# Attention's keys and queries: one transfer per term, queries issued by ScalarE, own rows gathered later

**Profile.** The page is one execution under the profiler, slowest core; times in us unless marked ns, Lnnn a source line. Parts: engine busy times, 40 slices in busy tenths (PEclk is TensorE's granted clock), DMA queues, the critical chain, the costliest instruction groups (busy, mean ns, idle before and its releaser), DMA issues. The chain is left out here.

```text
span 1728.8 us, 22880 instructions; the slowest of 8 cores (1715.7 to 1728.8 us)
## 1 busy us (share of the span) xinstructions
PE 1290.1 (75%) x8380; PEld 503.4 (29%) x8380; DVE 1359.3 (79%) x1706; ACT 1013.1 (59%) x1731; POOL 872.2 (50%) x435
## 2 busy tenths in 40 slices
PE   5467676767777777767866455367799999996996
PEld 2122232322332322222322123212233333323664
DVE  3698998998998998998998995175689888871113
ACT  3667568668668668678577454204577777774220
POOL 3377787887887888888878884410000000000000
PEclk9696796996987987988978668657899999998998
DMA  3131332332242241321422331376300111000000
GB/s 81 39 83 54 62 86 63 74 104 75 63 103 82 73 108 60 112 85 45 122 62 73 99 91 50 102 175 163 118 28 29 38 37 32 25 1 1 1 0 12
DMA packets 71364, 117.07 MB, mean 68 GB/s; under 512 B 7997, under 2 KB 48325, under 8 KB 69717
## 3 DMA queue, kind: packets, MB, share of 16 engines
q1 hardware_dynamic: 70677, 114.05, 24.1%
q0 software_dynamic: 576, 1.57, 0.4%
HBM read 94.89 MB, written 20.71 MB: 67 GB/s over the span
## 5 line engine op out<-in xcount | busy, mean ns | idle before, releaser
L632 DVE TENSOR_TENSOR_SCAN mamba_hs<-m_bank,mamba_carry,mamba_dBx 128x512 f32<-128x512 f32 x512 | 621.4, 1261 | 26.3 <-issue 22.0
L509 POOL TENSOR_TENSOR mamba_hc<-mamba_hs,mamba_c_rows 128x2048 f32<-128x2048 f32 x127 | 587.6, 4626 | 86.7 <-DVE mamba_hs L632 54.9
L878 ACT ACTIVATE m_bank<-mamba_delta,mamba_a_neg 128x512 f32<-128x512 f32 x512 | 352.2, 690 | 288.0 <-DVE mamba_hs L632 285.7
L1483 ACT ACTIVATE attention_probs<-attention_bank 128x512 f32<-128x512 f32 x512 | 268.3, 602 | 179.6 <-PE attention_bank L1572 179.5
L618 DVE TENSOR_TENSOR mamba_dBx<-m_bank,mamba_dx 128x1536 f32<-128x1536 f32 (+1 forms) x128 | 247.3, 1932 | 21.1 <-PE m_bank L1113 20.9
L1135 PE MATMUL m_bank<-mamba_hc,mamba_ident 32*32 32x512 f32 x4096 | 172.8, 706 | 82.5 <-POOL mamba_hc L509 79.3
L1581 PE MATMUL attention_bank<-attention_kst,attention_qst 96*128 96x512 bf16 x512 | 206.6, 407 | 37.0 <-DMA attention_qst<-q_scratch 35.8
L1572 PE MATMUL attention_bank<-attention_qst,attention_kst 99*128 99x512 bf16 x512 | 194.9, 389 | 24.1 <-DMA attention_kst<-k_scratch 20.7
L1454 POOL COPY attention_vh<-attention_vtok 128x512 f32<-128x512 f32 x16 | 9.8, 612 | 390.7 <-PE attention_bank L1595 355.0
L1512 DVE TENSOR_REDUCE attention_mx<-attention_bank 128x1 f32<-128x512 f32 x256 | 160.4, 683 | 43.4 <-PE attention_bank L1581 43.4
L1512 DVE TENSOR_REDUCE attention_mx_early<-attention_bank 128x1 f32<-128x512 f32 x256 | 163.1, 683 | 33.6 <-PE attention_bank L1581 30.0
(11 more groups left out here) (194 smaller groups left out, 1532.9 us busy)
## 6 DMA issues: line engine op xcount, KB each, us to landing
mamba_c_rows<-rows_scratch SPq DMA_DIRECT2D x64, 512.0 KB, 4.6
mamba_b_rows<-rows_scratch SPq DMA_DIRECT2D x80, 256.0 KB, 5.9
k_scratch<-mamba_k_parts SPq DMA_DIRECT2D x48, 128.0 KB, 6.2
attention_kst<-k_scratch SPq DMA_DIRECT2D x16, 384.0 KB
mamba_xin<-in_x SPq DMA_DIRECT2D x8, 512.0 KB, 6.9
src_scratch<-mamba_srcc SPq DMA_DIRECT2D x8, 512.0 KB, 2.9
v_scratch<-mamba_xn SPq DMA_DIRECT2D x8, 512.0 KB, 6.0
attention_kst<-k_scratch SPq DMA_DIRECT2D x16, 256.0 KB
```

The source lines that it names most:

```text
L509: nc.gpsimd.tensor_tensor(hc[:, u % 2, :, :], hs[:, u % 2, :, :], c_rows[:, n % C_SLOTS, u % C_GROUP:u % C_GROUP + 1, :].broadcast_to((P, ...
L632: nc.vector.tensor_tensor_scan(hs[:, u % 2, ct, :], bank[:, DA_BANKS[n % 2], :], dBx[:, u % 2, ct, :], carry[:, u % NS, ct:ct + 1], ALU.mu ...
L878: nc.scalar.activation(bank[:, DA_BANKS[n % 2], :], delta[:, c % 2, ct, :], ACT.Exp, scale=a_neg[:, ct, s:s + 1]).then_inc(dA_ready, 1)
L1483: nc.scalar.activation(probs[:, n // 2 % NP, n % 2, :], bank[:, SCORES + n % RING, :], ACT.Exp, scale=float(HD) ** -0.5).then_inc(exp_done, 1)
```

**Old kernel.**

| | before |
|---|---|
| median of 3 runs | 1728.26 us (1727.58 to 1733.06) |
| profiled execution | 1730.55 us |
| its span, slowest core | 1728.8 us (cores: 1715.7 to 1728.8) |
| attention begins | about 1108 us |
| PE busy (matmul) | 1290.1 us, 75% of the span |
| DVE busy | 1359.3 us, 79% |
| ACT busy | 1013.1 us, 59% |
| POOL busy | 872.2 us, 50% |
| PE in 1105 to 1135 us / 1135 to 1190 us | 2.62 us / 37.63 us busy, granted clock 0.50 / 0.53 |
| PE in 1300 to 1400 us | 99.87 us busy, granted clock 1.00 |

**Task.**

```python
x = x + _layernorm(mamba(_layernorm(x)))        # x: 1 x 4096 x 256
src = _layernorm(x)
# the feed-forward layer: attention over all 4096 tokens, then 8 experts, top 2
q = (src @ Wq + bq).reshape(B, T, 16, 16)       # 16 heads of 16
k = (src @ Wk + bk).reshape(B, T, 16, 16)
v = (src @ Wv + bv).reshape(B, T, 16, 16)
scores = einsum('bqhd,bkhd->bhqk', q, k) * 16 ** -0.5
out = einsum('bhqk,bkhd->bqhd', softmax(scores), v).reshape(B, T, 256) @ Wo + bo
y = _ln(src + out)
x = x + _layernorm(_ln(y + moe(y)))
```

**Change tried.** A head's keys were loaded by three transfers, which took 3, 2 and 1 terms; they are now loaded by six of 16 rows (128 KB) each. The first head's queries go from three transfers, two of them with a broadcast, to six. All query transfers move from SyncE's program to the start of ScalarE's. The own rows (eight indirect DMAs of GpSimd) are gathered after the value copy with `h == 4`, not at the start. The bytes are the same, and the number of signals waited for follows.

```diff
-QUERY_GROUPS = tuple((QUERY_PARTS.index(n), n, QUERY_PARTS.count(n)) for n in range(SPLITS))
-KEY_GROUPS = tuple((first, KEY_PARTS[first], count) for first, _, count in QUERY_GROUPS)
+OWN_ROWS_HEAD = 4
...
-            engine.wait_ge(k_in[h % KEY_SLOTS], 16 * len(KEY_GROUPS) * (h // KEY_SLOTS + 1))
+            engine.wait_ge(k_in[h % KEY_SLOTS], 16 * TERMS * (h // KEY_SLOTS + 1))
...
             def load_keys(h):
-                for first, n0, count in KEY_GROUPS:
-                    sp.dma_start(kst[first * HD:(first + count) * HD, h % KEY_SLOTS * T:(h % KEY_SLOTS + 1) * T],
-                                 scr.k[n0:n0 + count, h * HD:(h + 1) * HD, :]).then_inc(k_in[h % KEY_SLOTS], 16)
+                for i, n in enumerate(KEY_PARTS):
+                    sp.dma_start(kst[i * HD:(i + 1) * HD, h % KEY_SLOTS * T:(h % KEY_SLOTS + 1) * T],
+                                 scr.k[n, h * HD:(h + 1) * HD, :]).then_inc(k_in[h % KEY_SLOTS], 16)
             load_keys(0)
-            for first, n, count in QUERY_GROUPS:
-                sp.dma_start(qst[first * HD:(first + count) * HD, 0:CH],
-                             scr.q[n:n + 1, 0:HD, :].broadcast_to((count, HD, CH))).then_inc(q_in, 16)
             load_keys(1)
-            for i, n in enumerate(QUERY_PARTS):
-                sp.dma_start(qst[i * HD:(i + 1) * HD, CH:].rearrange("r (h t) -> r h t", t=CH),
-                             scr.q[n, HD:, :].rearrange("(h r) t -> r h t", r=HD)).then_inc(q_more_in, 16)
             sp.dma_start(vtok[:, :, :], scr.v.rearrange("(t p) d -> p t d", p=P)).then_inc(v_in, 16)
...
         def _(pool):
...
-            pool.wait_ge(rows_in, 16)
-            for dst, src in ((own.src, scr.src), (own.x1, scr.x1)):
-                for t in range(TT):
-                    nc.gpsimd.indirect_dma_start(...)
...
                 nc.gpsimd.tensor_copy(vh[:, h % 2, :, 0:HD], vtok[:, :, h * HD:(h + 1) * HD]).then_inc(vh_ready, 1)
+                if h == OWN_ROWS_HEAD:
+                    pool.wait_ge(rows_in, 16)
+                    for dst, src in ((own.src, scr.src), (own.x1, scr.x1)):
+                        for t in range(TT):
+                            nc.gpsimd.indirect_dma_start(...)
...
         def _(act):
+            for i, n in enumerate(QUERY_PARTS):
+                act.dma_start(qst[i * HD:(i + 1) * HD, 0:CH], scr.q[n, 0:HD, :]).then_inc(q_in, 16)
+            for i, n in enumerate(QUERY_PARTS):
+                act.dma_start(qst[i * HD:(i + 1) * HD, CH:].rearrange("r (h t) -> r h t", t=CH),
+                              scr.q[n, HD:, :].rearrange("(h r) t -> r h t", r=HD)).then_inc(q_more_in, 16)
             act.wait_ge(consts, CONSTS)
...
-            pe.wait_ge(q_in, 16 * len(QUERY_GROUPS))
+            pe.wait_ge(q_in, 16 * TERMS)
```

More of the change, by code:

```diff
@@ L1440, in _ @@
             nc.gpsimd.memset(kst[KR:P, :], 1.0).then_inc(ones_set, 1)
-            pool.wait_ge(rows_in, 16)
-            for dst, src in ((own.src, scr.src), (own.x1, scr.x1)):
-                for t in range(TT):
-                    nc.gpsimd.indirect_dma_start(
-                        out=dst[:, t, :], out_offset=None, in_=src,
-                        in_offset=bass.IndirectOffsetOnAxis(ap=own_tokens[:, t:t + 1], axis=0)).then_inc(own_rows_in, 16)
             pool.wait_ge(ones_set, 1)
@@ L1454, in _ @@
                 nc.gpsimd.tensor_copy(vh[:, h % 2, :, 0:HD], vtok[:, :, h * HD:(h + 1) * HD]).then_inc(vh_ready, 1)
+                if h == OWN_ROWS_HEAD:
+                    pool.wait_ge(rows_in, 16)
+                    for dst, src in ((own.src, scr.src), (own.x1, scr.x1)):
+                        for t in range(TT):
+                            nc.gpsimd.indirect_dma_start(
+                                out=dst[:, t, :], out_offset=None, in_=src,
+                                in_offset=bass.IndirectOffsetOnAxis(ap=own_tokens[:, t:t + 1], axis=0)).then_inc(own_rows_in, 16)
             pool.wait_ge(own_rows_in, 16 * 2 * TT)
```

**Forecast.** Only transfer waits at attention's start were taken to bound the kernel: 16 + 20.7 us is 37, plus 4 or less 3 for the queries, say 39 us saved. Predicted 1689 us, range 1677 to 1702.

**Outcome.** The edit saved 1.5% of the run time.

The kernel after the change takes 1703.39 us (median of 6 runs; the kernel before, beside it, 1732.03 us). The ratio is 0.9851, 95% interval 0.982 to 0.9882, so about 26 us less (1732.03 x 0.0149), where 39 us were forecast. A few runs of most kernels of this document were disturbed by some per cent, and they are left out of all ratios and comparisons.

What follows compares the result with a forecast made beforehand.

Steps and rivals of the forecast that it cites:

- Its sum for the grouped keys: Start of attention: one engine carries 384 KB of a head's grouped keys, 19 us, and the first queries queue behind it.
- first matmul: Start of attention: with six key transfers per head it begins near 1116 instead of 1132.38 us, saving about 16 us.
- Rival of the prediction: Keys: 16-row transfers keep to one engine, twelve later heads lose 13 us each, about 1885 us; chance of slower 0.02.
- wait for the other heads' queries: Early attention: this 4.09 us wait may go, or grow by about 3 us as queries compete with 4 MB of values.
- wait for the third head's keys: Early attention: this 12.05 us wait goes, as keys get out early once SyncE is not held back by queries.
- wait for the fifth head's keys: Attention, fifth head: this 8.64 us wait goes, as keys get out early once SyncE is not held back by queries.
- own rows beside the fourth head: Gather moved later in attention: costs GpSimd about 10 us behind the fifth head, where it idles; nothing in the sum.
- Queries on ScalarE: Early attention: SyncE, which needed 29.70 us for six queries, is freed, so two later key waits go, 20.7 us.

**Why the forecast had the side right and the size too large.**

**The main cause.** Splitting the keys' transfers is the whole gain. With the keys per term alone attention took 438.8 us per core against 466.0 us before and 439.1 us with the whole change; with all the rest of the change but grouped keys the kernel took 1.0019 times the time of before (0.9989 to 1.005). A grouped transfer has 3 or 2 as its outermost count and ran on 3 or 2 engines (DMA share 0.19, then 0.13, in a steady head), one of 16 rows on all 16 (share 1.02), and one of 8 rows on half (0.54 to 0.59). A head's keys took about 14 us, 5 us and 10 us. The prediction read from the shares that a grouped transfer is spread over its 3 or 2 terms and one of 16 rows over all engines, and that held. Its sum for the grouped keys did not: it put 384 KB of a head's keys on one engine, 19 us. By its own reading it is 128 KB of the three-term transfer, 128 KB of the two-term one and 8 KB of the last, 264 KB, which is 13 us at 20 GB/s (an estimate), and a head's keys took about 14 us. That leaves about 10 of the 24 us to the first matmul for which the prediction has no account. The gather of the own rows filled the DMA engines then (share 1.09 from 1124 to 1128 us); whether it held up the first queries is not shown. The saving of 16 us did not rest on that sum, as it goes by the 3 to 5 us with six transfers.

The Trainium skill ("DMA: Bandwidth & Descriptors", section "Why a DMA increments its semaphore by 16 and not by 1") states that the number of engines is the largest up to 16 that divides the slowest dimension larger than one on both sides; by that rule 48 rows from 3 x 16 give 3, and 8 rows give 8. This case's shares (0.19, 0.13, 1.02, and 0.54 to 0.59 for 8 rows) agree with it.

**Rival of the prediction.** A 16-row transfer confined to one engine, with 1885 us, did not come: the share of 1.02 and the 5 us for a head's keys rule it out. It was also reckoned with 24.6 us per head, where a steady head takes 24.3 us.

Term by term, slowest core of before against slowest core of after:

| term | forecast | measured |
|---|---|---|
| first matmul | -16 | -14.6 (24.4 to 9.8 us after the start) |
| wait for the other heads' queries | -4 to +3 | -1.7 (4.09 to 2.41) |
| wait for the third head's keys | -12.05 | -3.9 (12.05 to 8.13) |
| wait for the fifth head's keys | -8.64 | -11.3 (that head 35.6 to 24.3 us) |
| own rows beside the fourth head | 0 | +8.1 (that head 24.3 to 32.4 us) |

The measured terms add up to -23.4 us; 1.4 us more went elsewhere, 469.7 to 444.9 us in all. Two steps failed, and they are 16 us together. By luck the fifth head made good 2.7 us of it: the prediction counted its wait alone, but in the kernel before the granted clock was 0.50 to 0.51 from 1234 to 1244 us, during and behind the wait, and this went too.

The measured column sets core 7 of the kernel before against core 1 of the kernel after. On core 7 alone, from which all terms of the forecast were read, attention fell by 33.5 us (469.7 to 436.2), with a wait of 6.88 us left for the third head's keys and no stall beside the gather. After the change core 7 ended at 1697.3 us and core 1, with the stall, at 1700.9 us. So of core 1's 8.1 us at most 3.6 us lengthened the kernel in this execution.

**First failed step: that the third head's wait would be gone, as its keys are issued early.** They are issued early, but they land behind all that is ahead of them, and 8.13 us of the 12.05 us stayed. From the stage's start to that point the DMA engines were busy all the time (share 1.04) and moved 9.0 MB (177 GB/s x 50.93 us). The prediction let transfers of 16 rows run at 3 to 5 us per head and did not add up the queue: keys of three heads, all queries and 4 MB of values. The wait that stayed is a limit by throughput, not by order: with the third head's keys moved ahead of the values it vanished, the wait for the queries grew to 8.01 us, and the ratio to before was 0.9852, against 0.9851 with the whole change.

A rate per engine taken from few busy engines also doesn't hold for 16: 60 GB/s on 0.17 of them was some 20 GB/s each, but with all 16 busy the keys moved at 131 GB/s, 8 each. The Trainium skill ("SBUF — State Buffer", section "Door 1: The DMA port swizzle") gives 104 GB/s measured for one transfer to partitions 0 to 15, as those reach only 4 of 16 ports. No run here shows one such transfer by itself; six in a row to different partitions moved at 131 to 197 GB/s, which lies above that figure and far below the 350 GB/s seen while the values moved.

**Second failed step: that the own rows cost nothing, since GpSimd idles there.** GpSimd did idle, but beside the gather the other engines stalled: that head took 28.3 to 32.4 us on cores 0 to 3, against 24.3 us. With the gather back at the start no head stalled, and attention took 437.6 us against 439.1 us; but there the gather's 1 MB competes with the other heads' queries (their wait was 5.30 us on core 1 against 2.41 us), so no gain is seen either way. Why all compute engines stand still beside it is open: matmul, reduction and exponential stop together, and no late keys or values are named for it. The load of the DMA engines alone is not the reason, as core 5 had the same share (0.95 to 0.98) without a stall. A gather spread over several heads was not tried.

**Queries on ScalarE.** The prediction held that this frees SyncE's queue. It does not count: with the same twelve transfers back on SyncE the ratio is 0.9829 (0.9807 to 0.9852) against 0.9851. SyncE's long issues before were back-pressure from keys on few engines: six query transfers took 29.70 us behind grouped keys and 2.86 us behind keys per term. So the reason that the prediction gave for the early keys, queries out of SyncE's way, was wrong.

**The fifth head's keys.** The forecast that this wait would go held, but not by freeing SyncE of the queries: it also went with the queries left on SyncE. With grouped keys and the queries on ScalarE up to 3.4 us of it stayed. Note that on the cores of the kernel before, this wait varied from 0.89 to 8.85 us, so what the term is worth depends on the core that ends last.

**What to carry to other kernels.**

Look at the DMA share beside the GB/s: a low share while an engine waits for data can mean that the transfer runs on few engines; here its outermost count (3, 2, 8, 16) told how many. Once the share is 1.0, add up the bytes ahead of what is waited for, and take the rate from a stretch with the share at 1.0 and the same shape of transfer; changing the order or the issuing engine then only moves the wait. An idle engine's work is free only if what it starts, a gather here, doesn't disturb the others; read the length of the loop around it on all cores.

**What the runs showed of the hardware that was not expected.**

- Spreading 16-row transfers over 16 engines makes them 3 times as fast (14 to 5 us per head) and not 5 times: 131 to 197 GB/s at a share of 1.02, against 49 to 55 GB/s at 0.13 to 0.19.
- Indirect gathers of GpSimd beside a busy loop cost 3 to 10 us on some cores and nothing on others (cores 0 to 3 in three kernels, cores 4 to 7 in another, which ran on another chip). On core 1 of the kernel after, TensorE, VectorE and ScalarE were idle together for over 2 us, and TensorE's granted clock was 0.50 for some us after it.
- Issuing a key transfer took 0.46 us when the queue was empty (12 in 5.48 us) and 2.8 us behind the values, when it was full (12 in 33.98 us). With the queries issued by SyncE it was 2.3 us there (12 in 27.88 us).
